# Two queues instead of one for the first loads of a cross-attention and FFN kernel

## The chip, the cores and the metric

The kernel runs on the 8 cores of one Trainium2 chip. Each core does the same program on its own two of the sixteen batch rows; nothing is exchanged between cores. The metric is device microseconds (us) of one execution, that of the slowest core.

## The reference

All is float32. Of x (16 x 64 x 512) and a context of the same shape the reference computes

```python
x = x + xattn(layernorm(x), ctx, ctx, positions, mask, Wq, Wk, Wv, Wo)   # 32 query heads, 8 key/value heads of 128
x = x + ffn(layernorm(x), U1, V1, U2, V2, b1, b2)                        # low rank 128, silu(gate) * up, inner 1376
```

In xattn, q comes from the normalised x, k and v from the context; q and k are rotated by tables of cosines and sines, whose rows are picked by `positions`; then masked softmax attention and the output projection follow.

## The kernel before

A core holds 2 x 64 = 128 rows, one on each partition. The weights of attention come in 24 units of 1 MB (a unit is what one key/value group needs of Wk, Wv, Wq or Wo), in the hand-written order `UNITS`: k0, v0, q0, q1, k1, q2, v1, q3, and then q and o in turn. A unit is four chunks of 128 x 512. `raw` holds six units; from the seventh on a load waits until the unit in its slot is used up.

To multiply in float32 at less cost, part of each unit (`SPLIT`: the first two to four of its chunks, none of k0 and v0) is split by ScalarE into a rounded high part (`wh`, function `high`) and by VectorE into the rest (`wl`, function `low`). TensorE then takes three float32r products for such a chunk, and a plain float32 product for the others. `PIECES`, `START_HIGH`, `START_LOW`, `EARLY`, `MID`, `LATE` and `END` set by hand after which step ScalarE and VectorE split which piece.

Each engine has its own instruction list and does it in order; semaphores join the lists. What matters here is the start:

- SyncE (queue 1) issues the transposed context `cf`, then k0, v0, q0 and q1 as sixteen pieces of 256 KB, one for each chunk (`first`), x ahead of the third (`X_AT`), the mask ahead of the thirteenth (`MASK_AT`), and then k1 and the rest as units of 1 MB. A piece, `cf` and x are each 128 rows of 2 KB.
- ScalarE issues the positions (`pos`, 128 rows of 4 bytes) on its own queue (queue 10), loads the table of the square root, splits `cf` into `ch`, and takes the square root of the layernorm (`deviation`).
- VectorE waits first of all for `pos`, makes the row indices `idx` of it, makes `cl`, then waits for x and does the layernorm (`stats`, `ve`, `xn`), and then `rows_lower`, `low`, `rope_products`.
- GpSimd waits for `idx`, gathers the rotation table `rope` by it, then the mask, then adds the products of the rotation (`rotate`).
- TensorE multiplies k0 (four chunks) and half of v0 (`X_AFTER = 2`), then waits for `xn`, transposes it (`transpose_rows`), finishes v0, and goes on to q0, q1 and the rotated heads:

```python
            project(("k", 0))
            project(("v", 0), range(X_AFTER))
            pe.wait_ge(ident_ok, 1)
            pe.wait_ge(xn_ok, 1)
            transpose_rows(xn, 0).then_inc(tq_full, 1)
```

After k1 is split and the first scores stand (`scores(0)`), VectorE masks them into `sm` (`mask_scores(0)`, line 502); from there the loop over the eight groups runs, then the FFN.

Of the kernel before, what the change touches and what calls it, by code (L numbers as in the profile page):

```python
# [64 lines left out]
INNER = 3  # L65
OUTS = 3
RAW, PARTS = 6, 4
X_AT, MASK_AT = (0, 2), (3, 0)
BY_CHUNKS = 4
GRAIN = 1  # L70

# [4 lines left out]
def xattn_ffn(nc, t):  # L76
    es = ExitStack()
    with es:
        def sb(name, shape, dt=F32):
            return es.enter_context(nc.sbuf_tensor(name, shape, dt))  # L80
# [4 lines left out]
        def sem(name):  # L85
            return es.enter_context(nc.semaphore(name))


        x, xn, y = sb("x_rows", [P, E]), sb("xn", [P, E]), sb("y", [P, E])
# [7 lines left out]
        raw = sb("raw", [P, RAW, CHUNKS, E])  # L97
# [47 lines left out]
        chunk_in = [[sem(f"chunk_in{n}_{c}") for c in range(CHUNKS // GRAIN)] for n in range(BY_CHUNKS)]  # L145
        x_in, c_in, pos_in, mask_in, rope_in = (sem(n) for n in ("x_in", "c_in", "pos_in", "mask_in", "rope_in"))
# [31 lines left out]
        def multiplied(u):  # L178

            if u[0] == "o":  # L180
                return output_ok, u[1] + 1
            return projected_ok, PROJECTIONS.index(u) + 1
# [12 lines left out]
        @block.sync  # L195
        def _(sp):
            def unit(n):
                u, g = UNITS[n]
                if n >= RAW:

                    sp.wait_ge(*multiplied(UNITS[n - RAW]))
                sp.dma_start(raw[:, n % RAW], t["w" + u][g]).then_inc(raw_in[n % RAW], 16)

            sp.dma_start(cf[:], t["ctxT"]).then_inc(c_in, 16)
            for n in range(BY_CHUNKS):
                for c in range(0, CHUNKS, GRAIN):
                    if (n, c) == MASK_AT:
                        sp.dma_start(mask_raw, t["mask"]).then_inc(mask_in, 16)
                    if (n, c) == X_AT:
                        sp.dma_start(x[:], t["x"]).then_inc(x_in, 16)  # L210
                    sp.dma_start(raw[:, n, c:c + GRAIN], t["first"][n, c // GRAIN]).then_inc(chunk_in[n][c // GRAIN], 16)  # L211
            for n in range(BY_CHUNKS, len(UNITS)):
                unit(n)
            sp.dma_start(u1[:], t["u1"]).then_inc(u1_in, 16)
            sp.dma_start(v1[:], t["v1"]).then_inc(v1_in, 16)
            sp.dma_start(u2[:, 0:CH - 1, :], t["u2"]).then_inc(u2_in, 16)
            sp.dma_start(u2[0:CL, CH - 1, :], t["u2_tail"]).then_inc(u2_in, 16)
            sp.dma_start(v2[:], t["v2"]).then_inc(v2_in, 16)
            sp.dma_start(b1c[:], t["b1"]).then_inc(b1_in, 16)
            sp.dma_start(b1t[0:CL, :], t["b1_tail"]).then_inc(b1_in, 16)  # L220
            sp.dma_start(b2b[:], t["b2"].broadcast_to([P, E])).then_inc(b2_in, 16)
            for i, half in enumerate(HALVES):
                sp.wait_ge(out_ok, i + 1)
                sp.dma_start(t["out"][:, half], y[:, half]).then_inc(out_st, 16)
            sp.wait_ge(out_st, 16 * len(HALVES))
# [47 lines left out]

        @block.scalar
        def _(act):
            act.dma_start(pos[:], t["pos"]).then_inc(pos_in, 16)

            def copy(dst, src):
# [578 lines left out]
```

## Time and profile before

| what | value |
|---|---|
| median of 3 runs | 115.77 us (115.58 to 116.45) |
| the profiled execution | 117.11 us |
| its span, slowest core (core 7) | 115.3 us |
| spans of the eight cores | 112.3 to 115.3 us |
| busy share on core 7: TensorE, VectorE, ScalarE, GpSimd | 89%, 72%, 57%, 23% |
| queue 1 (SyncE): packets, MB | 6416, 24.80 |
| queue 10 (ScalarE): packets, MB | 144, 0.00 |

Times in the rows are us from the first instruction of a core. The profiled execution is 1.8 us longer than the span of its slowest core, and 1.34 us above the median. In a timeline row the first number is the start, the second the duration, and the bracket is how long the engine had stood idle and what ended it; an engine's name with a q behind it means that its sequencer issued a DMA, and the time is that of issuing, not of moving data.

### The profile page before, as it was taken

The page shows a single profiled execution, that of the slowest core. Times are in us where ns is not written, and L with a number is a line of the kernel's source. Part 1 is how long each engine was busy: PE and PEld are TensorE (multiplying, and loading weights), DVE is VectorE, ACT ScalarE, POOL GpSimd, SP SyncE. Part 2 cuts the span into 40 slices and gives each one's busy share as a digit, 9 for nine tenths or more (in the row PEclk, how much of TensorE's full clock was granted, in tenths as well). Part 3 has the DMA queues.
Part 4 walks back from the last instruction along what each step waited for, and adds up shares of the span by engine and source line. Part 5 has one row for each costly group of instructions (what it writes and reads, how often), then busy time and mean ns, then how long its engine had stood idle before and what let it go on. Part 6 is the DMA issues. An engine that isn't in the chain of part 4 may idle for free.

```text
span 115.3 us, 1603 instructions; the slowest of 8 cores (112.3 to 115.3 us)
## 1 busy us (share of the span) xinstructions
PE 102.0 (89%) x519; PEld 74.4 (65%) x519; DVE 82.8 (72%) x145; ACT 65.7 (57%) x159; POOL 26.9 (23%) x28
## 2 busy tenths in 40 slices
PE   6997599888979998996999997998999998589980
PEld 6942235275647866755767766785778787489950
DVE  0317019807999999999999999999899446742522
ACT  5205051337876649498495893995997261743520
POOL 3130005740390706043061250250202000400000
PEclk9999999999999999999999999999999999985999
DMA  2996999999999999998008939918989600000002
GB/s 51 192 271 176 367 372 316 328 321 301 367 335 341 333 344 313 333 347 307 34 0 242 384 117 247 418 48 242 304 224 384 229 0 0 0 6 0 0 0 91
DMA packets 6615, 25.02 MB, mean 217 GB/s; under 512 B 1104, under 2 KB 1584, under 8 KB 4432
## 3 DMA queue, kind: packets, MB, share of 16 engines
q1 hardware_dynamic: 6416, 24.80, 66.4%
q0 software_dynamic: 48, 0.13, 0.5%
q8 instruction: 4, 0.07, 0.2%
q10 hardware_dynamic: 144, 0.00, 0.1%
q14 instruction: 3, 0.02, 0.1%
HBM read 24.67 MB, written 0.26 MB: 216 GB/s over the span
## 4 chain that ended last, share of the span: by engine, by line
DVE 38%; PE 24%; DMA 12%; SPq 9%; issue 7%; ACT 7%; DVEq 0%; ACTq 0%
DVE wl L418 17%; DMA raw<-wk_d 12%; PE YB L608 9%; DVE t L418 9%; SPq L211 8%; ACT probs L348 5%; PE QB L608 2%; PE OB L776 2%; DVE sm L502 2%; DVE rmax L504 2%; DVE ol L418 2%; PE QB L783 2%; PE OB L673 2%; DVE y L418 1%; DVE vl L418 1%
## 5 line engine op out<-in xcount | busy, mean ns | idle before, releaser
L418 DVE TENSOR_TENSOR wl<-raw,wh 128x1024 fp32r<-128x1024 f32 (+1 forms) x33 | 42.0, 1299 | 4.1 <-ACT wh L279 4.1
L279 ACT ACTIVATE wh<-raw 128x1024 fp32r<-128x1024 f32 (+1 forms) x33 | 29.9, 933 | 7.8 <-DMA raw<-first_d 3.0
L245 POOL TENSOR_TENSOR rot<-t 128x512 f32<-128x512 f32 x10 | 17.1, 1706 | 13.6 <-DVE t L418 13.6
L348 ACT ACTIVATE probs<-sm,rmax 128x64 f32<-128x64 f32 x32 | 10.7, 336 | 10.9 <-DVE rmax L504 10.9
L255 POOL TENSOR_TENSOR probs<-probs,rinv 128x256 f32<-128x256 f32 x8 | 4.9, 613 | 33.7 <-DVE rinv L509 33.7
L608 PE MATMUL QB<-wh,xh 128*128 128x512 f32 x24 | 10.8, 449 | 1.9 <-DVE wl L418 1.9
L418 DVE TENSOR_TENSOR t<-QB,rope 128x256 f32<-128x256 f32 (+1 forms) x24 | 10.7, 501 | 0.6 <-PE QB L608 0.6
L608 PE MATMUL YB<-wh,oh 128*128 128x512 f32 x23 | 11.1, 481 | 0.0
L649 PEld LDWEIGHTS SB<-kT,qT 128*128 128x128 f32 x64 | 8.1, 191 | 3.6 <-ACT qT L279 3.0
L608 PE MATMUL QB<-wh,xl 128*128 128x512 f32 x24 | 9.4, 393 | 0.0
L608 PE MATMUL QB<-wl,xh 128*128 128x512 f32 x24 | 9.4, 391 | 0.0
L608 PE MATMUL YB<-wh,ol 128*128 128x512 f32 x23 | 9.1, 397 | 0.0
L649 PE MATMUL SB<-kT,qT 128*128 128x64 f32 x64 | 8.3, 273 | 0.9 <-ACT qT L279 0.9
L608 PE MATMUL YB<-wl,oh 128*128 128x512 f32 x23 | 9.1, 395 | 0.0
L608 PE MATMUL QB<-raw,xf 128*128 128x512 f32 x16 | 7.9, 605 | 0.5 <-DMA raw<-first_d 0.5
L608 PEld LDWEIGHTS QB<-wh,xh 128*128 128x128 f32 x24 | 4.5, 188 | 4.4 <-issue 3.3
L608 PE MATMUL YB<-raw,cf 128*128 128x512 f32 x12 | 6.5, 649 | 0.9 <-DMA raw<-first_d 0.6
L635 PEld LDWEIGHTS TQ<-ident,rot 128*128 128x128 f32 x40 | 4.8, 140 | 2.9 <-POOL rot L245 1.6
L635 PE MATMUL TQ<-ident,rot 128*128 128x128 f32 x40 | 6.0, 273 | 0.8 <-POOL rot L245 0.8
L701 PE MATMUL OB<-ones 128*128 128x128 f32 x24 | 5.5, 428 | 1.0 <-DVE ones L420 1.0
L418 DVE TENSOR_TENSOR ol<-OB,oh 128x384 fp32r<-128x384 f32 (+1 forms) x8 | 4.8, 594 | 1.8 <-ACT oh L279 1.8
L348 ACT ACTIVATION_READ_ACCUMULATOR probs<-sm,rmax 128x1 f32 x32 | 6.0, 187 | 0.0
(124 smaller groups left out, 185.2 us busy)
## 6 DMA issues: line engine op xcount, KB each, us to landing
raw<-wo_d SPq DMA_DIRECT2D x8, 1024.0 KB, 8.5
raw<-wq_d SPq DMA_DIRECT2D x6, 1024.0 KB, 14.8
raw<-first_d SPq DMA_DIRECT2D x16, 256.0 KB, 9.9
v<-v_d SPq DMA_DIRECT2D x1, 1376.0 KB, 12.1
raw<-wk_d SPq DMA_DIRECT2D x1, 1024.0 KB, 13.3
raw<-wv_d SPq DMA_DIRECT2D x1, 1024.0 KB, 18.4
u<-u_d SPq DMA_DIRECT2D x1, 640.0 KB, 12.6
cf<-ctxT_d SPq DMA_DIRECT2D x1, 256.0 KB, 3.1
```

What stands on the lines that cost most here:

```text
L211: sp.dma_start(raw[:, n, c:c + GRAIN], t["first"][n, c // GRAIN]).then_inc(chunk_in[n][c // GRAIN], 16)
L245: nc.gpsimd.tensor_tensor(rot[:, r % 2], t1[:, r % 2], t2[:, r % 2], ALU.add).then_inc(rot_ok, 1)
L255: nc.gpsimd.tensor_tensor(columns(g), columns(g), per_row(rinv, g), ALU.mult).then_inc(sm_ok, 1)
L279: return nc.scalar.activation(dst, src, ACT.Copy)
L348: ins = nc.scalar.activation(probs[:, g % 2, c], sm[:, c], ACT.Exp, bias=rmax[:, g % 2, n:n + 1], accum_out=rsum[:, g % 2, n:n + 1])
L418: return nc.vector.tensor_tensor(o, a, b, op)
L502: nc.vector.copy_predicated(sm[:], mask8[:], SB[:, 0:2 * B * S]).then_inc(sm_masked, 1)
L504: nc.vector.reduce_max(rmax[:, g % 2], sm[:].rearrange("p (n k) -> p n k", k=S), AX.X, negate=True).then_inc(sm_max, 1)
L608: ins = nc.tensor.matmul(dst[:, cols], a, b, start=first and i == 0 and j == 0, stop=last and i == CHUNKS - 1 and j == len(pairs) - 1)
L635: ins = nc.tensor.transpose(TQ[:, c * P:(c + 1) * P], src[:, c * P:(c + 1) * P], ident[:])
L649: ins = nc.tensor.matmul(SB[:, c0:c0 + S], qT[:, g % 2, b, 2 * p:2 * p + 2, :].rearrange("p h q -> p (h q)"), kT[:, g, b * S:(b + 1) * S], ...
L701: nc.tensor.matmul(ZB[:, 0:P], ones[:], ones[:], start=True, stop=True)
```

## The change

The first and the third piece of k0, x and the positions are issued by ScalarE, in this order, and SyncE issues the rest: `cf`, the second and the fourth piece of k0, v0, q0, q1, the mask and the units. Sizes, buffers, semaphores and the order of work on all other engines stay.

```diff
-X_AT, MASK_AT = (0, 2), (3, 0)
+MASK_AT = (3, 0)
+
+BY_SCALAR = [(0, 0), (0, 2)]
...
                 for c in range(0, CHUNKS, GRAIN):
+                    if (n, c) in BY_SCALAR:
+                        continue
                     if (n, c) == MASK_AT:
                         sp.dma_start(mask_raw, t["mask"]).then_inc(mask_in, 16)
-                    if (n, c) == X_AT:
-                        sp.dma_start(x[:], t["x"]).then_inc(x_in, 16)
                     sp.dma_start(raw[:, n, c:c + GRAIN], t["first"][n, c // GRAIN]).then_inc(chunk_in[n][c // GRAIN], 16)
...
         def _(act):
+            for n, c in BY_SCALAR:
+                act.dma_start(raw[:, n, c:c + GRAIN], t["first"][n, c // GRAIN]).then_inc(chunk_in[n][c // GRAIN], 16)
+            act.dma_start(x[:], t["x"]).then_inc(x_in, 16)
             act.dma_start(pos[:], t["pos"]).then_inc(pos_in, 16)
```

## Rows read from the trace of the kernel before

**Rows 1.** Cores: span and mean granted clock of three of the eight.
```profile
core 0: 113.3 us, clock 0.987
core 1: 114.2 us, clock 0.970
core 7: 115.3 us, clock 0.985
```

**Rows 2.** Chain of waits, core 7, to 30 us: start, us, what.
```profile
12.36 13.29 DMA raw<-wk_d
...
28.50 0.46 DVE sm L502
```

**Rows 3.** Windows, core 7: length, busy per engine, clock, DMA share, GB/s.
```profile
4.00:6.00 2.00, 2.00 (x11) 2.00 (x11) 1.09 (x4) 0.44 (x1) 0.56 (x1) 1.00 0.84 164
...
10.00:12.00 2.00, 1.31 (x4) 0.36 (x2) 0.96 (x4) 1.19 (x2) 0.00 (x0) 1.00 0.59 183
12.00:14.00 2.00, 1.12 (x2) 0.30 (x2) 0.00 (x0) 0.00 (x0) 0.00 (x0) 1.00 1.03 392
14.00:24.00 10.00, 9.45 (x31) 4.77 (x32) 5.67 (x9) 3.40 (x5) 4.71 (x3) 1.00 1.02 336
40.00:60.00 20.00, 18.39 (x98) 13.07 (x97) 19.77 (x34) 14.52 (x45) 5.46 (x6) 1.00 0.73 248
```

**Rows 4.** Timeline, core 7, to 16 us.
```profile
0.73 0.40 ACTq L276 DMA_DIRECT2D pos<-pos_d  x1
...
2.57 5.86 SPq L211 DMA_DIRECT2D raw<-first_d  x10
...
4.00 0.15 DVE L423 TENSOR_SCALAR posf<-pos 128x1 f32<-128x1 int32 x1 [3.01 <-DMA pos<-pos_d]
...
4.47 0.69 DVE L418 TENSOR_TENSOR cl<-cf,ch 128x512 fp32r<-128x512 f32 x1
5.45 1.24 POOL L236 DMA_INDIRECT rope<-rope_table_d,idx  x1 [3.73 <-DVE idx L427]
...
8.35 0.69 DVE L484 BATCH_NORM_STATS2 stats<-x_rows 128x6 f32<-128x512 f32 x1 [3.18 <-DMA x_rows<-x_d]
...
10.52 0.55 DVE L488 TENSOR_SCALAR xn<-xn,root,refine 128x512 f32<-128x512 f32 x1
...
12.80 0.30 PEld L608 LDWEIGHTS OB<-raw,cf 128*128 128x128 f32 x2 [2.32 <-DMA raw<-first_d]
...
14.56 0.14 PEld L635 LDWEIGHTS TQ<-ident,xn 128*128 128x128 f32 x1 [0.24 <-issue]
14.99 0.60 PE L635 MATMUL TQ<-ident,xn 128*128 128x128 f32 x4
```

**Rows 5.** The page's DMA issues, core 7: the gather, us to landing.
```profile
rope<-rope_table_d,idx POOLq DMA_INDIRECT x1, 9.4
```

**Rows 6.** Timeline, core 0, 11 to 28 us.
```profile
11.66 0.30 PEld L608 LDWEIGHTS OB<-raw,cf 128*128 128x128 f32 x2 [0.61 <-DMA raw<-first_d]
...
13.48 0.60 PE L635 MATMUL TQ<-ident,xn 128*128 128x128 f32 x4
...
27.70 0.45 DVE L502 COPY_PREDICATED sm<-mask,SB 128x256 f32<-128x256 uint8 x1
```

**Rows 7.** Timeline, core 1, 10 to 29 us.
```profile
10.81 3.27 PE L608 MATMUL YB<-raw,cf 128*128 128x512 f32 x4 [2.12 <-DMA raw<-first_d]
...
16.04 0.60 PE L635 MATMUL TQ<-ident,xn 128*128 128x128 f32 x4
...
21.78 1.35 DVE L418 TENSOR_TENSOR t<-QB,rope 128x512 f32<-128x512 f32 x3 [0.55 <-PE QB L608]
...
24.62 1.06 ACT L279 ACTIVATE wh<-raw 128x1024 fp32r<-128x1024 f32 x1
...
28.39 0.46 DVE L502 COPY_PREDICATED sm<-mask,SB 128x256 f32<-128x256 uint8 x1
```

**Rows 8.** Windows, core 1, after that wait of TensorE; columns as in group 3.
```profile
11.40:14.80 3.40, 3.40 (x6) 1.38 (x5) 1.33 (x5) 1.58 (x3) 0.00 (x0) 0.50 0.96 311
```

## The prediction

> **What bounds the kernel now.** I read the spans of the cores first, then the chain of waits of the slowest core, then the windows by stage, then the timeline of the first 30 us on three cores. The windows show that from 40 to 60 us VectorE is busy 19.77 of 20 us [rows 3]: the loop over the groups is a rigid block that VectorE fills. It begins when the first scores are masked (`sm`), at 28.50 us on core 7, 27.70 on core 0 and 28.39 on core 1 [rows 2, 6, 7]. Taking these from the spans [rows 1] leaves 86.8, 85.6 and 85.8 us, so what a change of the start is worth is by how much it moves `sm`.
>
> Two things can hold `sm` up. On core 7 the chain of waits goes straight to the landing of k1: issued at 12.36, landed 13.29 us later at 25.65, and `sm` follows 2.85 us after [rows 2]. Core 1 shows the other: there ScalarE could split k1 at 24.62, so by the same 2.85 us `sm` could have come at 27.5, but it came at 28.39 [rows 7], because TensorE was late. From its transposes of xn at 16.04 to `sm` it needed 12.35 us [rows 7]. So: `sm` is the later of (k1 landed + 2.85) and (transposes + 12.35).
>
> The stream that ends with k1 is one long backlog: ten pieces were issued in 5.86 us, 0.59 us each [rows 4], or 447 GB/s, while the DMA engines moved 164 GB/s from 4 to 6 us and 183 from 10 to 12, and 336 from 14 to 24 [rows 3]. SyncE is ahead of what lands, so it isn't the cost of issuing that k1 waits for.
>
> **Part 1, the bytes and their order.** Nothing is added or left out: ahead of k1 the same pieces are moved. With equal turns for both queues, `cf` and the first piece run side by side, then the second and third, then the fourth and x, then v0's first piece beside the positions. k0 is complete at the same place as before (sixth of six), v0's first piece is seventh as before, and so k1 lands when it did. Price nothing; the cover is the backlog. x falls from the fourth place to the sixth. The positions fall from being alone in their queue to being behind three pieces in it.
>
> **Part 2, issuing.** SyncE is freed of three issues of 0.59 us each; worth nothing behind a backlog. ScalarE issues three more at about 0.40 us (the price of the positions [rows 4]), 1.2 us in all, ahead of its first table load. That load and `ch` move back by as much at most, and `cl` on VectorE, the next to need `ch`, stands behind the wait for the positions anyway. Price nothing.
>
> **Part 3, the positions come late, and VectorE waits for them first.** Now they are used at 4.00, though issued at 0.73 [rows 4], because they had a queue to themselves. Behind three pieces of 256 KB and beside SyncE's four they land about when v0's first piece does. That was 12.80 us on core 7 and 11.66 on core 0 [rows 4, 6]. The trace of before can't show this landing, so I bound it: if ScalarE's queue were served alone first, they would land after three pieces' worth, near x's old fourth place, 8.35 [rows 4]; if it had less than its turn, later than 12.80. I take v0's old time, the place that equal turns give: the gather on queue 0 lands 9.4 us after its issue at 5.45 [rows 4, 5], at 14.9, ahead of pieces that SyncE had issued before it, so another queue does get its turn, but no precedence.
>
> Queued on VectorE behind this wait are the three index operations, `cl` and the layernorm. From `posf` at 4.00 to the end of `cl` are 1.16 us (4.47 + 0.69 - 4.00); from `stats` at 8.35 to the end of `xn` 2.72 (10.52 + 0.55 - 8.35) [rows 4]; x has landed by then. So xn stands 3.9 us after the positions. TensorE's transposes follow 0.5 us later (weights at 14.56, matmul at 14.99 [rows 4], and the semaphore), and 12.35 later `sm`. Together `sm` = positions + 16.75:
>
> - core 7: 12.80 + 16.75 = 29.55 against 28.50, +1.05 us;
> - core 0: 11.66 + 16.75 = 28.41 against 27.70, +0.7 us.
>
> The break-even is positions 1.05 us (core 7) or 0.7 us (core 0) ahead of that place; before it, k1 still decides.
>
> The other follower is GpSimd's gather. It was issued 1.45 us after `posf` and landed 9.4 us after that [rows 4, 5], so on core 7 it lands at 12.8 + 10.9 = 23.7 at worst. It is first needed by the rotation of k0, which takes 1.35 us and must be through when q0 is rotated, 5.74 us after the transposes on core 1 [rows 7]; with transposes at 12.80 + 4.4 = 17.2 it must have landed by 17.2 + 5.74 - 1.35 = 21.6. So it costs between nothing (a gather 2 us quicker) and 2.1 us. I take 0.1, as the 9.4 us fell in the stretch in which core 7 moved least (183 GB/s [rows 3]).
>
> **Part 4, what TensorE's pause does.** Between v0's second chunk and the transposes there is now no pause to speak of: core 0 transposes at 13.48 [rows 6]. After the change it waits there for xn until 11.66 + 4.4 = 16.1, some 2.6 us. On core 1 a wait of 2.12 us ended at 10.81 [rows 7], and from 11.40 to 14.80 the granted clock was 0.50 (1.2 GHz), though TensorE was busy all of it [rows 8]. That core's `sm` came 0.9 us later than its k1 asked for (28.39 against 27.5). Core 7's weights waited 2.32 us too [rows 4], and it kept 1.00 [rows 3]. So the price lies between nothing and about 1.0 us for each core; the pause is longer than core 1's and the latest of eight cores counts, but not every core need fall and part of a fall can lie in the pause. I take 0.4.
>
> **The sum.** 0.7 (core 0, which stands nearer to the median run's slowest core than core 7 with its late stream) + 0.1 + 0.4 = +1.2 us. Against the profiled execution that is 117.11 + 1.2 = 118.3; the median lies 1.34 below that execution, so 115.77 + 1.2 = 117.0 us.
>
> A rule of the Trainium skill speaks to part 1. Its page "DMA: Bandwidth & Descriptors" (section "Issuing engines are not separate DMA queues") says that DMAs from ScalarE, SyncE and GpSimd run on the same 16 engines and interleave, so that a second issuing engine saves issue time alone; by that rule the trace agrees with a stream that lands no sooner. The same page (section "Queues, rings and completion order") has each engine take turns between its queues packet by packet, and by that the positions land where part 3 puts them.
>
> **The rivals.**
>
> *The early stream fills up (faster).* Early on the engines move half of what they do later. If two queues keep them fed, the stretches 4 to 6 and 10 to 12 could run at 336 instead of 164 and 183 GB/s [rows 3]: 2 x (172 + 153) = 650 KB, or 1.9 us. Then k1 lands 1.9 sooner, but the positions too: `sm` on core 7 = 29.55 - 1.9 = 27.65, 0.85 us sooner than before, and with the whole stretch from 4 to 12 so filled up to 2 us. It decides from 1 us on. That gives 114.6 us (113.8 to 115.3). For it: the DMA share was 0.59 from 10 to 12 on core 7, engines idle with pieces issued. Against: from 4 to 6 it was 0.84 at still less GB/s, so engines were occupied, not unfed. In the page "Perfetto Trace Analysis" (section "DMA Optimizations") the Trainium skill says that spreading DMAs over issuing engines may help where making descriptors is the bottleneck; the 0.59 us for each issue against the slower landing speak against that here.
>
> *The delay is hidden (no change).* The positions land a microsecond or more ahead of v0's first piece, k1 goes on deciding, 115.8 us (115.3 to 116.5). Also if ScalarE's queue is served with precedence, or no fall of the clock meets a late core.
>
> *The gather decides (slower still).* If it again needs 9.4 us, and the clock falls too: 0.7 + 2.1 + 0.4, 119.0 us.
>
> **How the numbers follow.** A measurement of this kernel can tell about 1% (1.16 us) from no change. The forecast case (+0.5 to +2.1) gets 0.50, of which 0.37 lies over 1% and 0.13 within; hidden 0.24, all within; the filled stream 0.20, of which 0.16 over 1% faster and 0.04 within; the gather 0.06. So slower 0.43, within 1% 0.41, faster 0.16. The forecast's own range is 116.3 to 117.9. The range for 8 in 10 cuts off the better half of the filled stream and most of the gather's case: 114.5 to 118.2.
>
> **What would show each step.** Right: `posf` starts at 10 to 13 us instead of 4, its wait ended by the DMA of the positions; `xn` ends 3.9 us later; TensorE waits for xn ahead of its transposes at 15 to 17; the gather lands near 20; k1 lands at 24 to 26 as before; the chain of waits to `sm` goes through TensorE and back to the positions on most cores; the rest from `sm` takes 85 to 87 us. Some cores show clock 0.50 around 14 to 18 us. Wrong: `posf` before 10, GB/s from 4 to 12 us near 330, or k1 landing before 23.5. The prediction is wrong in sign if the stream gains more than the positions lose, and wrong in size if the clock falls on all cores or on none.

## The result and the profile after

The changed kernel is slower: 1.0256 times the time before, 95% interval 1.0188 to 1.0323, which on 115.77 us is 118.7 us (117.9 to 119.5). Forecast were 117.0 and, for 8 in 10, 114.5 to 118.2. Slow executions, most of them with two or more cores at a granted clock of about 0.83 almost throughout, are left out of every ratio here, which leaves two of the changed kernel (119.00 and 119.65), and too few in the experiments that have no ratio below. The profiled execution took 119.65 us; its slowest core is now core 0, which answers to core 7 in [rows 1].

The cores: span and mean granted clock.

```profile
core 0: 117.8 us, clock 0.971
...
core 6: 115.9 us, clock 0.985
```

The chain of waits of core 0 (start, us, what) answers to [rows 2]. There it went from k1 straight to `sm`; k1 is not in it any more. It runs over the positions, the gather of the rope rows and VectorE's rotation:

```profile
2.13 11.42 DMA pos<-pos_d
...
15.01 8.00 DMA rope<-rope_table_d,idx
...
23.11 2.62 DVE t L423 x6
...
31.02 0.46 DVE sm L507
```

The timeline of core 0, to be read beside [rows 4, 6]:

```profile
0.73 0.89 ACTq L279 DMA_DIRECT2D raw<-first_d  x2
1.65 0.45 ACTq L280 DMA_DIRECT2D x_rows<-x_d  x1
2.13 0.52 ACTq L281 DMA_DIRECT2D pos<-pos_d  x1
...
10.34 0.74 SPq L204 DMA_DIRECT2D raw<-wk_d  x1
...
13.39 3.47 PE L613 MATMUL OB<-raw,cf 128*128 128x512 f32 x4 [2.32 <-DMA raw<-first_d]
13.57 0.15 DVE L428 TENSOR_SCALAR posf<-pos 128x1 f32<-128x1 int32 x1 [12.58 <-DMA pos<-pos_d]
...
15.01 1.24 POOL L238 DMA_INDIRECT rope<-rope_table_d,idx  x1 [13.29 <-DVE idx L432]
...
16.78 0.55 DVE L493 TENSOR_SCALAR xn<-xn,root,refine 128x512 f32<-128x512 f32 x1
...
17.47 0.63 PE L640 MATMUL TQ<-ident,xn 128*128 128x128 f32 x4 [0.62 <-DVE xn L493]
...
23.11 1.35 DVE L423 TENSOR_TENSOR t<-YB,rope 128x512 f32<-128x512 f32 x3 [1.68 <-DMA rope<-rope_table_d,idx]
...
31.02 0.45 DVE L507 COPY_PREDICATED sm<-mask,SB 128x256 f32<-128x256 uint8 x1
```

The positions come into use at 13.57, 0.18 us after v0's first piece at 13.39; VectorE stood 12.58 us for them. x, which stands ahead of them, was late too: issued at 1.65, it landed 11.3 us later, at 12.9, and the third load of SyncE's queue, issued beside it, after 8.3 us (the DMA issues of core 0, cut to that moment; the last number is us from issue to landing). On the eight cores x landed 0.7 to 3.1 us after that third load.

```profile
raw<-first_d SPq DMA_DIRECT2D x1, 256.0 KB, 8.3
x_rows<-x_d ACTq DMA_DIRECT2D x1, 256.0 KB, 11.3
```

xn ends at 17.33, and TensorE transposes at 17.47, 3.90 after the positions. The gather goes out 1.44 us after `posf`, takes 8.00 us where [rows 5] had 9.4, and this time VectorE waits for it, 1.68 us ahead of the rotation of k0. `sm` follows 8.01 us after the gather's landing at 23.01. The span less `sm` is 117.8 - 31.02 = 86.8 us, what it was on core 7 before.

In the windows of core 0 (columns as in [rows 3]) the loop over the groups is as it was, VectorE 19.82 of 20 us. The early stream moved 203 GB/s over the first 12 us:

```profile
0.00:12.00 12.00, 9.21 (x32) 6.39 (x32) 0.17 (x1) 2.11 (x3) 0.93 (x7) 1.00 0.78 203
...
40.00:60.00 20.00, 18.41 (x98) 13.43 (x96) 19.82 (x30) 12.29 (x40) 6.36 (x5) 1.00 0.74 252
```

The same core of the kernel before moved 204 in that time, so two queues didn't fill it:

```profile
0.00:12.00 12.00, 9.87 (x33) 6.89 (x34) 3.78 (x13) 3.80 (x6) 2.17 (x8) 1.00 0.76 204
```

From 4 to 12 us core 7 had moved 207 GB/s before, where the other seven had moved 255 to 283; after the change the eight moved 257 to 291. The 164 and 183 GB/s of core 7, on which the rival of the filled stream was built, were that core's.

Nor did k1 come sooner. On core 0 it was issued at 10.34 and needed 15.2 us, so it landed at 25.5 (the page's DMA issues, beside [rows 5]). Over the eight cores it landed from 23.9 to 25.5, and before from 23.7 to 25.7.

```profile
raw<-wk_d SPq DMA_DIRECT2D x1, 1024.0 KB, 15.2
...
rope<-rope_table_d,idx POOLq DMA_INDIRECT x1, 8.0
```

**Three terms give `sm` on five of the eight cores, and on the other three TensorE's clock adds to them.** The table takes one row of each kind from each core's timeline: when k1, the transposes and the gather were there, and what each asks of `sm`. 2.86 and 12.35 are the two terms of the prediction (2.85 there); 8.01 is what core 0 shows from the gather's landing to `sm`. The latest of the three is in bold.

| core | `posf` | k1 landed, +2.86 | transposes, +12.35 | gather landed, +8.01 | `sm` | over the latest |
|---|---|---|---|---|---|---|
| 0 | 13.57 | 25.53, 28.39 | 17.47, 29.82 | 23.01, **31.02** | 31.02 | 0.00 |
| 1 | 11.77 | 23.88, 26.74 | 15.68, 28.03 | 21.09, **29.10** | 29.11 | 0.01 |
| 2 | 10.66 | 24.07, 26.93 | 14.56, 26.91 | 20.76, **28.77** | 28.77 | 0.00 |
| 3 | 11.61 | 24.64, 27.50 | 15.52, 27.87 | 20.92, **28.93** | 29.33 | 0.40 |
| 4 | 11.02 | 24.73, **27.59** | 14.94, 27.29 | 19.33, 27.34 | 27.58 | -0.01 |
| 5 | 10.60 | 24.37, **27.23** | 14.51, 26.86 | 18.87, 26.88 | 28.29 | 1.06 |
| 6 | 13.05 | 24.95, 27.81 | 16.95, 29.30 | 22.65, **30.66** | 30.74 | 0.08 |
| 7 | 10.82 | 24.24, 27.10 | 14.73, 27.08 | 19.35, **27.36** | 28.52 | 1.16 |

On six cores the gather is the latest of the three. On the three with something over (3, 5 and 7) TensorE's clock fell after the wait for xn. On core 5 it stood 2.13 us until 14.51, and then ran at 0.50 (1.2 GHz), busy all of the stretch (window of core 5, columns as above); the four products of v0 after it took 3.15 us there and 1.88 on core 1, which kept 1.00:

```profile
14.50:17.90 3.40, 3.39 (x7) 1.90 (x8) 0.90 (x2) 2.03 (x3) 0.00 (x0) 0.50 0.99 362
```

On cores 0, 2 and 6 it fell to 0.50 as well, at 13.0, 14.8 and 17.4, and at most 0.08 us is over: there the fall lies under the wait for the gather. Core 4, with the quickest but one of the eight gathers (6.86 us), goes by k1 as before.

From `sm` to the end there is one more difference between cores. On every core of these profiles whose clock fell to 0.50 between 98 and 106 us, the rest from `sm` took 86.7 to 86.9 us; on the cores that kept 1.00 from `sm` up to 110 us it took 85.1 to 85.4. Core 0 had such a fall (window of core 0 below), and so had core 7 before, so the difference between these two is that of `sm`. But core 6, without one, ended 1.9 us ahead of core 0, though its `sm` came only 0.28 earlier. The prediction took the rest as fixed for each core; which core this fall meets is worth 1.7 us, more than the whole forecast.

```profile
105.20:108.60 3.40, 3.40 (x19) 3.40 (x18) 1.32 (x5) 1.20 (x4) 0.00 (x0) 0.50 0.00 0
```

### The profile page after: what moved, and what is told of

The parts are those of the page before. It is cut to its first block, busy times and chain, and to the rows that moved or that the text cites. A ratio compares the mean times of both kernels' runs of the same rounds, so it can differ in the third digit from the quotient of the medians.

```text
span 117.8 us, 1603 instructions; the slowest of 8 cores (113.2 to 117.8 us)
## 1 busy us (share of the span) xinstructions
PE 102.7 (87%) x519; PEld 74.8 (64%) x519; DVE 83.0 (70%) x145; ACT 65.2 (55%) x159; POOL 26.4 (22%) x28
## 4 chain that ended last, share of the span: by engine, by line
DVE 40%; PE 26%; DMA 16%; issue 8%; ACT 7%; ACTq 1%; DVEq 0%; POOLq 0%
DVE wl L423 16%; DVE t L423 11%; DMA pos<-pos_d 10%; PE YB L613 9%; DMA rope<-rope_table_d,idx 7%; ACT probs L353 5%; PE QB L613 4%; PE OB L781 2%; DVE sm L507 2%; DVE rmax L509 2%; DVE ol L423 2%; PE QB L788 2%; PE OB L678 1%; DVE vl L423 1%; DVE y L423 1%
## 5 line engine op out<-in xcount | busy, mean ns | idle before, releaser
L613 PE MATMUL OB<-raw,cf 128*128 128x512 f32 x8 | 5.3, 808 | 2.3 <-DMA raw<-first_d 2.3
L613 PE MATMUL YB<-raw,cf 128*128 128x512 f32 x12 | 6.0, 610 | 0.8 <-DMA raw<-first_d 0.8
## 6 DMA issues: line engine op xcount, KB each, us to landing
raw<-wk_d SPq DMA_DIRECT2D x1, 1024.0 KB, 15.2
```

What stands on the lines that cost most here:

```text
L613: ins = nc.tensor.matmul(dst[:, cols], a, b, start=first and i == 0 and j == 0, stop=last and i == CHUNKS - 1 and j == len(pairs) - 1)
```

## The experiments

The accounts to be told apart: the gather behind late positions decides; the layernorm behind late positions does; TensorE's clock does; or the second queue costs something by itself. Ratios are to the time of the kernel before, taken beside each.

**Positions first in ScalarE's queue** (against the changed kernel): neither the layernorm's wait nor the gather is late by them, the pieces still go by two queues.

```diff
+            act.dma_start(pos[:], t["pos"]).then_inc(pos_in, 16)
             for n, c in BY_SCALAR:
...
             act.dma_start(x[:], t["x"]).then_inc(x_in, 16)
-            act.dma_start(pos[:], t["pos"]).then_inc(pos_in, 16)
```

> The changed kernel with one line moved: ScalarE issues the positions first, then the first and the third piece of k0 and x. Theory (the positions stand in a queue behind three pieces, and the index chain, the gather and the layernorm wait for them): posf starts at 4 to 6 us instead of 13.6, the gather lands by 15, xn follows x by 2.7 us, the masked scores follow k1 by 2.85 us on nearly all cores, and the time is that of before, ratio 0.99 to 1.01. Rival A (two queues slow the early stream, or x in the sixth place is what costs): still slower, 1.015 to 1.03, with posf early.

Measured 1.0071 (1.0002 to 1.0139). `posf` is back at 3.8 to 5.6 and the gather lands at 12.5 to 15.0, long before its use. Core 0 is again the picture of before, k1 at 23.40 and `sm` 2.86 later:

```profile
23.42 1.06 ACT L284 ACTIVATE wh<-raw 128x1024 fp32r<-128x1024 f32 x1 [0.71 <-DMA raw<-wk_d]
...
26.26 0.45 DVE L507 COPY_PREDICATED sm<-mask,SB 128x256 f32<-128x256 uint8 x1
```

So by the two ratios the place of the positions makes nearly three quarters of the loss, and the second queue brings nothing. A small loss is left, and `sm` didn't follow k1 on nearly all cores as expected: on five it came 0.4 to 1.0 us later. On three cores the clock fell to 0.50 at 8.2, 8.6 and 13.2 us, and there `sm` went by the transposes (12.34 to 12.39 before it), up to 1.0 us after what k1 asked for. On core 6 the clock stayed at 1.00, and the gather had landed at 14.46; there the chain of waits comes from x, which landed at 13.21 from its late place, through the layernorm and the transposes to `sm`, 12.54 after these and 0.41 after what k1 asked for:

```profile
2.13 11.08 DMA x_rows<-x_d
...
16.09 0.64 PE TQ L640 x4
...
28.63 0.47 DVE sm L507
```

So a late layernorm can hold `sm` up by itself, with the gather early. On core 2, 0.47 late, none of the three terms nor a fall accounts for it; its chain goes through VectorE's rotation and split of q.

**Positions late, one queue** (against the kernel before): the two costs without the second queue.

```diff
                     sp.dma_start(raw[:, n, c:c + GRAIN], t["first"][n, c // GRAIN]).then_inc(chunk_in[n][c // GRAIN], 16)
+                    if (n, c) == (1, 0):
+                        sp.dma_start(pos[:], t["pos"]).then_inc(pos_in, 16)
...
-            act.dma_start(pos[:], t["pos"]).then_inc(pos_in, 16)
```

> The kernel before, all on SyncE as it was, with the positions alone moved: from ScalarE's queue to SyncE's, behind v0's first piece. Theory: posf starts at 10.5 to 13.5 us, the gather lands 9.5 us later, and the time rises as in the changed kernel, ratio 1.01 to 1.03, though there is one queue. Rival A (two queues or x cost): ratio 0.995 to 1.005.

One execution counts, 117.02 us, some 1% over the time before; no interval. The profile, read on cores 0, 1, 6 and 7 (granted clock 0.985 to 1.000), shows the same chain as the changed kernel: on core 0 the gather lands at 21.04 and `sm` comes 8.19 later.

```profile
11.50 0.15 DVE L424 TENSOR_SCALAR posf<-pos 128x1 f32<-128x1 int32 x1 [10.51 <-DMA pos<-pos_d]
...
21.13 1.35 DVE L419 TENSOR_TENSOR t<-YB,rope 128x512 f32<-128x512 f32 x3 [1.77 <-DMA rope<-rope_table_d,idx]
...
29.23 0.45 DVE L503 COPY_PREDICATED sm<-mask,SB 128x256 f32<-128x256 uint8 x1
```

So a loss by this chain needs no second queue. That the whole of it comes without one isn't shown: on these cores v0's first piece came into use at 11.68 at the latest, against 13.39 in the changed kernel, and `sm` at 29.54, against 31.02.

**Layernorm late alone, one queue** (against the kernel before): VectorE waits for v0's first piece after it has made the indices.

```diff
+            dve.wait_ge(*arrived(("v", 0), 0))
             dve.wait_ge(ch_ok, 1)
```

> The kernel before with one wait more: after the three index operations VectorE waits for v0's first piece, and only then goes on to cl and the layernorm. So the layernorm is as late as in the changed kernel and the gather as early as before. Theory B (the gather decides, the layernorm and TensorE's pause are hidden beneath it): ratio 1.000 to 1.008, TensorE pauses 2 us ahead of its transposes and some cores show clock 0.50 there. Theory C (the layernorm and the clock decide, the gather merely comes last): 1.015 to 1.03.

No ratio. Cores 0 to 3, whose granted clock was 0.985 to 1.000, took 112.3 to 112.6 us; the same four took 112.3 to 114.2 before. On core 0 `cl`, and with it the layernorm, waited until 11.40; the transposes came 3.47 later, and `sm` still followed k1:

```profile
11.40 0.69 DVE L418 TENSOR_TENSOR cl<-cf,ch 128x512 fp32r<-128x512 f32 x1 [5.08 <-DMA raw<-first_d]
...
14.87 0.63 PE L636 MATMUL TQ<-ident,xn 128*128 128x128 f32 x4 [1.46 <-DVE xn L489]
...
24.61 1.06 ACT L279 ACTIVATE wh<-raw 128x1024 fp32r<-128x1024 f32 x1 [0.30 <-DMA raw<-wk_d]
...
27.45 0.44 DVE L503 COPY_PREDICATED sm<-mask,SB 128x256 f32<-128x256 uint8 x1
```

The pause of 2 us and the fall of the clock that were expected didn't come: TensorE waited 0.9 to 1.5 us for xn on these cores and kept 1.00.

**The same with two queues** (the first experiment and this wait together).

> The first experiment (positions first) with one wait more: VectorE waits for v0's first piece ahead of cl and the layernorm. All loads but the positions, and the lateness of the layernorm, are as in the changed kernel; only the gather is early. Theory B (the gather decides): the masked scores come 12.4 to 13.5 us after the transposes, the ratio is 1.007 to 1.017, so that more than half of the changed kernel's loss is gone. Theory C (layernorm and clock decide): 1.02 to 1.03.

Two executions count, 115.73 and 117.33 us, no ratio; the second has no profile, and what made it longer is open. In the first, spans of 111.2 to 113.7 us; `sm` at k1 + 2.86 on six cores, with transposes from 13.7 to 14.9. A layernorm as late as this costs nothing on most cores; on core 5, with the latest transposes (14.91), `sm` came 0.44 us after what k1 asked for, 12.47 after the transposes. The latest cores of the changed kernel, with transposes at 16.95 and 17.47, aren't reached: from there the table's middle term passes the first. The one core with an early gather whose transposes waited for xn beyond 15 us is core 6 of the first experiment (16.09), and `sm` went by the transposes there. What a fall of the clock behind that wait would cost with the gather early was not run.

**Gather late alone** (against the kernel before): GpSimd waits for v0's third piece, all else is as it was.

```diff
             pool.wait_ge(idx_ok, 1)
+            pool.wait_ge(*arrived(("v", 0), 2))
```

> The kernel before with one wait more: GpSimd waits for v0's third piece (13 to 14.5 us) before it issues the gather; the layernorm is as early as before. Theory B (the gather decides): the gather lands 7.5 to 9.5 us later, at 21 to 23.5, the rotation of k0 starts at once, the masked scores come 8.0 us after it, and the ratio is 1.01 to 1.03. Theory C (layernorm and clock): 0.995 to 1.005.

Four executions, 120.09 to 120.71 us, on the profiled one (120.25) 1.038 times the 115.9 that the kernel before took beside it (no interval). With transposes at 12.3 to 13.8 us on all cores, it is slower than the changed kernel, so the gather is enough by itself. On core 4 it lands at 19.83 and `sm` comes 8.01 later, the third term to the hundredth:

```profile
19.92 1.35 DVE L419 TENSOR_TENSOR t<-YB,rope 128x512 f32<-128x512 f32 x3 [3.12 <-DMA rope<-rope_table_d,idx]
...
27.84 0.46 DVE L503 COPY_PREDICATED sm<-mask,SB 128x256 f32<-128x256 uint8 x1
```

In the profile the excess over the changed kernel is the clock's: without it the latest landing, 22.11, asks for `sm` at 30.12, and it came at up to 31.61. On five cores `sm` came 9.0 to 9.6 us after the landing, 1.0 to 1.6 more. On core 6 TensorE waited 2.04 us for the rotated k0 (timeline), and from 25.30 to 28.70 it had 0.50 (window):

```profile
23.55 0.66 PE L636 MATMUL TQ<-ident,rot 128*128 128x128 f32 x4 [2.04 <-POOL rot L246]
```

```profile
25.30:28.70 3.40, 3.40 (x11) 2.35 (x10) 1.22 (x1) 1.19 (x3) 0.42 (x1) 0.50 1.01 320
```

**Positions third in ScalarE's queue** (against the changed kernel: ahead of x instead of behind it): how late may they be?

```diff
-            act.dma_start(x[:], t["x"]).then_inc(x_in, 16)
             act.dma_start(pos[:], t["pos"]).then_inc(pos_in, 16)
+            act.dma_start(x[:], t["x"]).then_inc(x_in, 16)
```

> The changed kernel with the positions in third place of ScalarE's queue, behind two pieces and ahead of x. Theory (each piece ahead delays them by the time of two pieces, since the queues take turns, and the gather decides only from about 18.5 us on): posf starts at 8 to 10.5 us instead of 10.6 to 13.6, the gather lands at 17 to 20, near the time at which the rotation of k0 could start anyway, and the masked scores are held up by TensorE after a late x: ratio 1.005 to 1.015, between the first experiment and the changed kernel. Rival (any late index chain costs the full price): 1.02 or more.

Measured 1.0036 (0.9984 to 1.0088), less than expected, and no core was held up by TensorE after the late x. `posf` at 7.9 to 10.3, and `sm` at k1 + 2.86 on all eight cores. By the table's terms the gather may land 8.01 - 2.86 = 5.15 us ahead of k1; core 2 stands on that edge, with its gather at 19.27 and k1 at 24.43:

```profile
10.33 0.15 DVE L428 TENSOR_SCALAR posf<-pos 128x1 f32<-128x1 int32 x1 [9.34 <-DMA pos<-pos_d]
...
19.37 1.35 DVE L423 TENSOR_TENSOR t<-YB,rope 128x512 f32<-128x512 f32 x3 [0.81 <-DMA rope<-rope_table_d,idx]
...
24.45 1.06 ACT L284 ACTIVATE wh<-raw 128x1024 fp32r<-128x1024 f32 x1 [1.04 <-DMA raw<-wk_d]
...
27.29 0.45 DVE L507 COPY_PREDICATED sm<-mask,SB 128x256 f32<-128x256 uint8 x1
```

One swap of two lines takes the loss away, as far as this interval tells: it lay in the positions' last place, behind x.

**x sixth in one queue** (the kernel before with `X_AT, MASK_AT = (1, 0), (3, 0)`).

> The kernel before, with x alone moved on SyncE's queue from the fourth to the sixth place, where the changed kernel has it. Theory (what is left of the first experiment's loss is x): x lands at 9.5 to 11.5 on most cores, xn 2.7 us later, the transposes wait for it on some cores, ratio 1.002 to 1.01. Rival A (two queues): 0.995 to 1.002.

Measured 1.0011 (0.9942 to 1.0080): with one queue x's place costs nothing that can be measured, so the small cost that was expected of it isn't seen.

**Positions and x first, the second and fourth piece after them** (against the changed kernel): k1's bytes as before, positions and x early.

```diff
-BY_SCALAR = [(0, 0), (0, 2)]
+BY_SCALAR = [(0, 1), (0, 3)]
...
+            act.dma_start(pos[:], t["pos"]).then_inc(pos_in, 16)
+            act.dma_start(x[:], t["x"]).then_inc(x_in, 16)
             for n, c in BY_SCALAR:
...
-            act.dma_start(x[:], t["x"]).then_inc(x_in, 16)
-            act.dma_start(pos[:], t["pos"]).then_inc(pos_in, 16)
```

> Two queues again, but ScalarE issues the positions, then x, then the second and fourth piece of k0, and SyncE the rest. Theory: positions at 4 to 5.5, x at 5 to 7, the transposes wait for v0's second chunk alone, the masked scores follow k1 by 2.85 us on all cores, k1 lands when it did: ratio 0.99 to 1.003. Rival A (two queues slow the early stream): 1.005 or more, with k1 landing later than in the kernel before.

A miss: 1.0132 (0.9986 to 1.0278, which doesn't exclude no change). k1 landed when it always did (23.0 to 25.4), but k0's pieces came with gaps, since x went ahead of them. On core 3 TensorE waited 2.13 us until 8.67, its clock stood at 0.50 from 10.0 on, the transposes came at 16.31 and `sm` 12.33 after them, 0.8 later than k1 asked for (timeline, then window):

```profile
8.67 1.10 PE L613 MATMUL YB<-raw,cf 128*128 128x512 f32 x2 [2.13 <-DMA raw<-first_d]
...
16.31 0.60 PE L640 MATMUL TQ<-ident,xn 128*128 128x128 f32 x4
...
25.02 1.06 ACT L284 ACTIVATE wh<-raw 128x1024 fp32r<-128x1024 f32 x1 [0.25 <-DMA raw<-wk_d]
...
28.64 0.45 DVE L507 COPY_PREDICATED sm<-mask,SB 128x256 f32<-128x256 uint8 x1
```

```profile
10.00:13.40 3.40, 2.89 (x4) 1.34 (x5) 1.32 (x5) 1.57 (x3) 0.00 (x0) 0.50 1.05 352
```

**The changed kernel again**, in a later series.

> The changed kernel as it is, beside the next one. Theory: on every core the positions land 0.1 to 0.4 us after v0's first piece, the gather is issued 1.45 us later and lands 7 to 8.5 us after that, the rotation of k0 starts within 0.3 us of its landing, and the masked scores come 8.0 us (or, where the clock falls, up to 9.5) after it; ratio 1.02 to 1.035. If the first timing was one late core by chance: ratio 1.005 to 1.015.

Measured 1.0249 (1.0086 to 1.0412). The three terms, with 8.01 fixed from the run above, give `sm` to 0.02 us on six of the eight cores, and on the two others, 0 and 2, 0.7 and 1.1 us are over; their clock stood at 0.50 from 17.8 and 16.4 us on. The slowest core, 7, had no such fall and again went by its gather, landed at 22.24:

```profile
22.33 1.35 DVE L423 TENSOR_TENSOR t<-YB,rope 128x512 f32<-128x512 f32 x3 [1.47 <-DMA rope<-rope_table_d,idx]
...
30.25 0.46 DVE L507 COPY_PREDICATED sm<-mask,SB 128x256 f32<-128x256 uint8 x1
```

**Positions first on SyncE** (against the changed kernel: `sp.dma_start(pos...)` ahead of `cf`, and not on ScalarE).

> The changed kernel with the positions alone moved: first on SyncE's queue, ahead of the context. ScalarE keeps the two pieces and x in their places. Theory: posf starts at 3.5 to 6 us, the gather lands by 15.5 and decides nothing, ratio 0.997 to 1.010, so at least two thirds of the changed kernel's loss is gone by one line. Rival A (two queues or x in the sixth place): 1.015 or more.

Measured 1.0127 (0.9986 to 1.0268): by the middle value half of the loss is gone, less than expected and less than with the positions third, though the intervals overlap. Four cores had 0.50 from 7.7 to 9.1 us on, after TensorE had waited 1.7 to 2.9 us for the context or for k0; on core 4 it was 2.87 us. The slowest core, 7, had no such fall; its k1 landed late, at 26.14. Core 4, timeline and window:

```profile
8.58 6.91 PE L613 MATMUL YB<-raw,cf 128*128 128x512 f32 x8 [2.87 <-DMA cf<-ctxT_d]
...
29.39 0.45 DVE L507 COPY_PREDICATED sm<-mask,SB 128x256 f32<-128x256 uint8 x1
```

```profile
8.60:14.80 6.20, 6.20 (x7) 2.32 (x8) 3.20 (x9) 2.28 (x4) 0.00 (x0) 0.50 1.00 307
```

**More warm-up matmuls before the first weights** (`WARM_START` 18 instead of 12; their results are not used), in the kernel before and in the one just told.

> The kernel before with 18 instead of 12 dummy products at TensorE's start, so that they reach to about 7 us instead of 6.1. Theory D (TensorE's pauses between k0's pieces, and the fall of the clock after them, cost something on the cores on which TensorE holds the scores up): fewer cores with clock 0.50 before 20 us, ratio 0.993 to 1.000. Rival: k1's landing decides anyway, ratio 0.998 to 1.004.

> The kernel of the tenth experiment (positions first on SyncE) with 18 instead of 12 dummy products. Theory D (what is left of the loss once the gather is early is TensorE's pause at 6 to 8 us and the clock after it, on 4 of 8 cores there): no core with clock 0.50 before 12 us, the masked scores 2.86 us after k1 on at least 7 cores, ratio 0.997 to 1.005. Rival E (what is left is a later landing of k1 on the latest core): the clock stays, and the ratio is still 1.008 to 1.015.

Measured 0.9969 (0.9911 to 1.0028) and 1.0000 (0.9946 to 1.0054). The first doesn't decide between its two expectations. Its core 6 shows that the three terms aren't the whole list: with no fall of the clock `sm` came 1.01 us after what k1, the latest of them, asked for, and the chain of waits goes through VectorE's split `wl` (2.28 us). In the second no clock fell early on any core, and `sm` was k1 + 2.86 to 2.92 on all eight; core 4 again, with its wait now 1.63 us and 1.00 in the same window:

```profile
10.50 2.84 PE L613 MATMUL YB<-raw,cf 128*128 128x512 f32 x6 [1.63 <-DMA raw<-first_d]
...
27.82 0.45 DVE L507 COPY_PREDICATED sm<-mask,SB 128x256 f32<-128x256 uint8 x1
```

```profile
8.60:14.80 6.20, 4.57 (x11) 1.96 (x11) 2.98 (x9) 1.69 (x3) 0.00 (x0) 1.00 0.99 307
```

That part of the loss left in the variants with early positions is the clock after the gaps between k0's pieces is shown in the traces of the cores named, but not in the times: the intervals of the last two variants of the changed kernel overlap, and the slowest core of the first was one with a late k1. No version beat both kernels.

## Why the prediction was wrong

The sign and the start of the mechanism, late positions, were right. The path from them was not: the chain was forecast to go through the layernorm and TensorE on most cores, and on six of eight the gather was the latest term. The sum came out at 2.52 us in `sm` (31.02 against 28.50) where +1.2 was forecast.

- **Bytes and issuing (nothing): right.** k1 landed when it did. By the page "DMA: Bandwidth & Descriptors" of the Trainium skill (section "Issuing engines are not separate DMA queues") a second issuing engine saves issue time alone; the landings of k1 agree: 22.8 to 26.7 us in all runs with two queues, 22.8 to 25.7 in those with one. The pairing of the loads was not as forecast, as x landed 0.7 to 3.1 us after the piece that it was to run beside. That cost nothing in the changed kernel, where the positions came after x; with the positions first it held up core 6.
- **The place of the positions: right.** They came into use 0.16 to 0.24 us after the first weights of v0 did, on all eight cores.
- **The layernorm's term (+0.7): too small, by the core that was taken.** From the positions to the transposes it was 3.90 us, not 4.4: they followed xn by 0.14 us, and the 0.43 between weights and product in [rows 4] was an earlier product still running. But the latest of eight cores counts, not core 0 of the profile before: its positions came at 13.57, not at 11.66, and its transposes alone ask for 29.82, +1.32. The trace had it: core 7's 12.80 stood in [rows 4].
- **The gather's term (+0.1): this step failed.** The deadline itself was sound: the prediction's own numbers put 12.35 - 5.74 + 1.35 = 7.96 us from the landing to `sm`, and 8.01 were measured. What failed was its price: 0.1 stands for a gather of 21.7 - 12.80 - 1.45 = 7.45 us, taken because 9.4 seemed slow. It was 8.00 on core 0 and 8.16 on core 6 (6.8 to 8.7 over the eight). The half microsecond too much ahead of the transposes (4.4 for 3.90) had also put the deadline too late. Together it added 31.02 - 29.82 = 1.20 us on core 0. The case "the gather decides", priced at 119.0, is what happened, and got a chance of 0.06. That 118.7 comes so near to 119.0 is in part luck: the case wanted a gather of 9.4 us and 0.4 for the clock, where the gather took 8.00 and the clock cost core 0 nothing, and the later positions made up for part of it. A better duration would not have been read off the kernel before, whose eight gathers took 7.3 to 9.4 us with 7.5 in the middle. What the sum lacked is a comparison of the two chains, since both start at the positions: the gather's takes 1.44 us, the gather and 8.01, the layernorm's 3.90 + 12.35 = 16.25. So the gather decides as soon as it takes more than 6.80 us, and all eight did before and all eight do now (6.83 to 8.65).
- **TensorE's clock (+0.4): there, but not in the sum.** Six cores fell to 0.50 at 13 to 17.4 us, as foreseen. The pause ahead of it was not the 2.6 us forecast for core 0: TensorE waited 0.62 us for xn there, 1.78 on core 4 and 2.08 to 2.15 on the others, and the fall of core 0 came in its wait of 2.32 us for v0's first piece. It cost 0.4 to 1.2 us on cores 3, 5 and 7 and nothing on core 0, where the work that it slowed waited for the gather anyway.
- **The rest from `sm`: right**, 85.1 to 86.8 us, but with the two levels told above.

So +1.32 + 1.20 + 0 against +0.7 + 0.1 + 0.4. What was missed besides: while k1 decided on most cores, a late gather or layernorm had slack to be late in; now their spread passes to the end. `sm` came between 26.5 and 28.5 us before and between 27.6 and 31.0 after, and a median core lost only 1.0 us (spans 113.2 and 114.2) where the slowest lost 2.5.

## What to carry to other kernels

A small load has followers of its own: before it is moved to the end of a queue, each chain that starts from it wants its length and its deadline, and here the longer chain (positions, index, gather, rotation: 17.45 us to `sm`) went through a second DMA. Add both chains up from the load that they share, and see from which duration on the second is the longer: here 6.80 us, less than any of the gathers before (7.3 to 9.4). Take the lateness of the latest core, since that one sets the time. If both queues run a backlog, put what is small and has followers ahead of what is big and has none: one place forward, ahead of x, took the loss from 2.6% to 0.4% (-0.2 to 0.9).

## What the runs showed of the hardware

- A 0.5 KB transfer behind three 256 KB ones came into use 0.16 to 0.24 us after a fourth big one of the other queue, on all eight cores. The two queues didn't keep step as closely all the way: the third load of one landed 0.7 to 3.1 us after the third of the other.
- The gather of 128 rows of 1 KB took 6.7 to 9.6 us from issue to landing in every kernel, early or late in the stream. By the fit in the section "Anatomy of one DMA — SWDGE (gpsimd) path" of the page "DMA: Bandwidth & Descriptors" of the Trainium skill, 2.0 us and the bytes at 436 GB/s, an estimate for it would be 2.3 us. The measurement decides: under a backlog of other queues no gather here came near that.
- Waits of TensorE for xn of nearly the same length (2.08 to 2.15 us on six cores of the changed kernel) were followed by a granted clock of 0.50 on five of them and not on core 1, which waited 2.10 and kept 1.00. In its second timing only two of five such waits (2.07 to 2.18 us) were. What a fall cost went from nothing to 1.6 us, by whether the slowed work was itself waited for.
- A fall of the granted clock to 0.50 that began between 98 and 106 us made the rest from `sm` 86.7 to 86.9 us on every core that had one, against 85.1 to 85.4 on cores without: some 1.7 us, on now one core and now another.
